# Newton steps of two tiles on GpSimd, and new places for the bound, two set-asides, the doubts and a high part

## The edit

Four Newton and shift steps of tiles (1, 0) and (1, 1) go from VectorE to GpSimd, ahead of its second `add_bias2`. The bound's product goes ahead of the first product of sample 1 on TensorE, and its copy from VectorE to ScalarE. `set_aside(1, 0)` goes forward on ScalarE, `set_aside(2, 1)` back on VectorE. `doubts` goes forward to behind `set_aside(1, 1)`, and with the column sums' bank read by then, the first half of the first product of layer 2 goes into that bank. The high part `g_high(1, 0)` goes from VectorE to GpSimd. `g_low(1, 1)` goes behind `hub_value(1)`, the outputs of sample 0 and `excess(1)` change places. All of these lines are in the diff; lines that stay are shown only beside them.

```diff
+    NORM_ON_POOL = TILES[2:4]
+    NORM_ON_DVE = tuple(tile for tile in TILES if tile not in NORM_ON_POOL)
...
-        def sem_per_tile(name):
-            return [[sem(f"{name}{n}_{k}") for k in range(KT)] for n in range(B)]
+        def sem_per_tile(name, first=0):
+            return [[sem(f"{name}{n}_{k}") for k in range(KT)] if n >= first else None for n in range(B)]
...
         s_norm = sem("norm_ready")
+        s_inverse = sem("inverse_std_ready")
+        s_norm_pool = sem("norm_ready_on_pool")
         s_warm = sem("table_loaded")
         s_h = sem_per_tile("h_ready")
-        s_hhi = sem_per_tile("h_hi_ready")
-        s_hlo = sem_per_tile("h_lo_ready")
+        s_hhi = sem_per_tile("h_hi_ready", 2)
+        s_hlo = sem_per_tile("h_lo_ready", 2)
         s_cs = sem("colsum_done")
...
                     ("gemm1_k1", 0, 0, 0), ("gemm1_k1", 0, 1, 1), ("colsum", 0, 1, KT),
-                    ("gemm1_k0", 1, 0, 2), ("bound_all",), ("gemm1_k1", 1, 0, 2), ("colsum", 1),
+                    ("bound_all",), ("gemm1_k0", 1, 0, 2), ("gemm1_k1", 1, 0, 2), ("colsum", 1),
                     ("gemm1_k0", 1, 1, 0), ("gemm1_k1", 1, 1, 0), ("colsum", 2), ("colsum", 3), ("sums",),
...
+        def in_colsum_bank(n, m, cols):
+            return (n, m) == GEMM2_ORDER[0] and cols.start == 0
...
+            if in_colsum_bank(n, m, cols):
+                return ps_cs[:, cols]
             if cols.stop - cols.start < HALF and cols.stop == N:
...
+            def norm(n, k):
+                y, t1, t2 = (nrm[:, n, z, k:k + 1] for z in range(3))
+                scale = rstd[:, n, k:k + 1]
+                pool.wait_ge(s_var, TURN[n, k] + 1)
+                pool.wait_ge(s_inverse, NORM_ON_POOL.index((n, k)) + 1)
+                link(pool.tensor_scalar(t1, meanvar[:, n, k, 1:2], EPS, y, ALU.add, ALU.mult))
+                link(pool.tensor_scalar(t2, t1, y, -0.5 * HS ** -2, ALU.mult, ALU.mult))
+                link(pool.tensor_scalar(scale, t2, 1.5, y, ALU.add, ALU.mult))
+                pool.tensor_scalar(nmr[:, n, k:k + 1], meanvar[:, n, k, 0:1], scale, -1.0, ALU.mult, ALU.mult
+                                   ).then_inc(s_norm_pool, 1)
...
+            def g_high(n, m):
+                pool.wait_ge(s_q8, KT)
+                pool.wait_ge(s_g[n][m], 1)
+                pool.tensor_scalar(g_split[:, n, 0, m], g_f32[:, n, m], 1.0, q8[:, n, m:m + 1], ALU.mult, ALU.add
+                                   ).then_inc(s_ghi[n][m], 1)
...
             add_bias2(0, 0)
+            for tile in NORM_ON_POOL:
+                norm(*tile)
             add_bias2(0, 1)
...
             set_hubs_f32(0, hubs[0])
+            g_high(1, 0)
             gather(pool, pool.tensor_copy, hubs[2], 2)
...
+            def bound_copy():
+                act.wait_ge(s_bound_all, 1)
+                nc.scalar.activation(setup[:, LARGEST, :], ps_bound, ACT.Copy).then_inc(s_large, 1)
...
-                act.wait_ge(s_norm, TURN[n, k] + 1)
+                if (n, k) in NORM_ON_POOL:
+                    act.wait_ge(s_norm_pool, NORM_ON_POOL.index((n, k)) + 1)
+                else:
+                    act.wait_ge(s_norm, NORM_ON_DVE.index((n, k)) + 1)
                 nc.scalar.activation(h_f32[:, n, k], x_sb[:, n, k], ACT.Relu,
...
             h_tile(1, 1)
+            bound_copy()
             set_aside(0, 0)
...
             h_tile(3, 1)
+            set_aside(1, 0)
             h_high(3, 0)
...
             h_high(3, 1)
-            set_aside(1, 0)
             q_values()
...
             g_high(1, 1)
+            excess(1)
             set_aside(3, 1)
             g_tile(2, 0)
-            excess(1)
             g_tile(2, 1)
...
-            def bound_copy():
-                dve.wait_ge(s_bound_all, 1)
-                V.tensor_copy(setup[:, LARGEST, :], ps_bound).then_inc(s_large, 1)
...
                 dve.wait_ge(s_std, TURN[n, k] + 1)
-                cn.mark(V.reciprocal(nrm[:, n, 0, k:k + 1], one(std, n, k)))
+                ins = V.reciprocal(nrm[:, n, 0, k:k + 1], one(std, n, k))
+                if (n, k) in NORM_ON_POOL:
+                    ins.then_inc(s_inverse, 1)
+                else:
+                    cn.mark(ins)
...
-            def g_high(n, m):
-                dve.wait_ge(s_q8, KT)
-                dve.wait_ge(s_g[n][m], 1)
-                V.tensor_scalar(g_split[:, n, 0, m], g_f32[:, n, m], q8[:, n, m:m + 1], None, ALU.add
-                                ).then_inc(s_ghi[n][m], 1)
...
                     bound_power()
-                newton_a(*tile)
-                if tile == TILES[4]:
-                    bound_copy()
+                if tile not in NORM_ON_POOL:
+                    newton_a(*tile)
                 bn_part(*then, 1)
-                newton_b(*tile)
+                if tile not in NORM_ON_POOL:
+                    newton_b(*tile)
                 if tile == TILES[3]:
...
                 bn_end(*then)
-                newton_c(*tile)
-                shift(*tile)
+                if tile not in NORM_ON_POOL:
+                    newton_c(*tile)
+                    shift(*tile)
                 if tile == TILES[2]:
...
             set_aside(1, 1)
+            doubts()
             bias1(0)
...
             hub_excess_of_mean(0)
-            set_aside(2, 1)
             add_q(0, 0)
...
             hub_value(0)
+            set_aside(2, 1)
             set_aside(3, 0)
             bias1(2)
-            g_high(1, 0)
             g_low(1, 0)
-            g_low(1, 1)
             hub_excess_of_mean(1)
             hub_value(1)
-            doubts()
-            output(0, 0, (0,))
+            g_low(1, 1)
+            output(0, 0)
+            output(0, 1, (0,))
             bias1(3)
-            output(0, 0, (1,))
             g_low(2, 0)
-            output(0, 1, (0,))
             g_low(2, 1)
...
-                unit_free("gemm2", n, m)
...
                 for cols in pieces(n, m):
+                    if in_colsum_bank(n, m, cols):
+                        pe.wait_ge(s_csread, NQ)
+                        pe.wait_ge(s_flagrows, 1)
+                    else:
+                        unit_free("gemm2", n, m)
                     if cols.stop - cols.start < HALF:
...
```

## The program it belongs to

```python
h = maximum(layernorm(x, axis=-1), 0)          # x: (32, 256, 1024), layernorm over the 1024
x = x + gnn(h, adj, b1, adj, b2)
# gnn, per sample, h seen as 1024 nodes with 256 features each:
fv  = h.mean over the 256 features             # one value per node
A   = adjacency: every node is joined to the nodes of rank 2 to 9 of fv (the 8 hubs),
      made symmetric, ones on the diagonal, rows divided by their degree
h1  = relu(A @ (h  @ adj.T + b1))
out =      A @ (h1 @ adj.T + b2)
```

## The kernel as it stood

| | |
|---|---|
| time, median of 3 runs | 73.74 us (73.44 to 73.89) |
| the profiled execution | 73.91 us, span of its slowest core 72.0 us |
| TensorE (PE) busy | 62.2 us, 86% of the span |
| VectorE (DVE) busy | 55.1 us, 77% |
| ScalarE (ACT) busy | 46.4 us, 64% |
| GpSimd (POOL) busy | 31.9 us, 44% |
| mean granted clock of TensorE, the 8 cores | 0.977 to 1.000 |

### Profiler output for the unedited kernel

One profiled execution on the slowest core, in us unless ns is written; L12 is line 12 of the kernel. 1 busy time (PEld: TensorE's weight loads), 2 busy tenths in 40 slices (PEclk: granted clock), 3 DMA queues, 4 the chain that ended last, 5 costly groups with the idle time before them and its releaser, 6 DMA issues.

```text
span 72.0 us, 1200 instructions; the slowest of 8 cores (71.0 to 72.0 us)
## 1 busy us (share of the span) xinstructions
PE 62.2 (86%) x306; PEld 31.1 (43%) x306; DVE 55.1 (77%) x165; ACT 46.4 (64%) x90; POOL 31.9 (44%) x98
## 2 busy tenths in 40 slices
PE   1999949999999999799699999996999699999200
PEld 1899824444243443273344434441443344447000
DVE  4735698999919998489568986979999999976400
ACT  1600266748584679989899499999999999100000
POOL 5000003787607999997940062386403995000000
PEclk9999999999999999999999999999999999999997
DMA  0698999994000000000000000000060680899830
GB/s 0 187 206 252 341 337 321 323 309 200 5 9 0 0 0 0 0 0 0 0 9 0 0 0 0 0 0 0 9 273 18 246 330 11 323 394 357 295 101 9
DMA packets 3169, 8.76 MB, mean 122 GB/s; under 512 B 340, under 2 KB 856, under 8 KB 3160
## 3 DMA queue, kind: packets, MB, share of 16 engines
q1 hardware_dynamic: 3008, 8.52, 34.7%
q10 hardware_dynamic: 152, 0.13, 0.5%
HBM read 4.46 MB, written 4.19 MB: 120 GB/s over the span
## 4 chain that ended last, share of the span: by engine, by line
PE 31%; ACT 23%; DVE 20%; issue 9%; DMA 7%; POOL 1%; SPq 1%; ACTq 0%; DVEq 0%; POOLq 0%
PE ps_ring L1203 15%; PE ps_ring L1176 13%; DMA x_sb<-x 7%; ACT g_f L577 6%; ACT h_f L544 5%; DVE stats L772 5%; ACT g_f L562 3%; DVE h_f L931 3%; PE ps_cs L1140 3%; DVE g_split L920 2%; ACT gt L595 2%; ACT fv L532 2%; ACT g_split L603 2%; POOL g_split L468 1%; ACT h_split L550 1%
## 5 line engine op out<-in xcount | busy, mean ns | idle before, releaser
L1203 PE MATMUL ps_ring<-g_split,w_t 128*128 128x512 f16 (+1 forms) x78 | 15.9, 362 | 1.2 <-POOL g_split L468 1.2
L772 DVE BATCH_NORM_STATS2 stats<-x_sb 128x6 f32<-128x512 f32 x16 | 10.8, 681 | 2.0 <-DMA x_sb<-x 2.0
L931 DVE SCALAR_TENSOR_TENSOR h_f<-ps_ring,sc,x_sb 128x512 f32<-128x512 f32 (+1 forms) x17 | 11.4, 707 | 1.1 <-PE ps_ring L1203 1.0
L1203 PEld LDWEIGHTS ps_ring<-g_split,w_t 128*128 128x128 f16 x78 | 7.5, 97 | 9.7 <-issue 2.0
L544 ACT ACTIVATE h_f<-x_sb,nmr,rstd 128x1024 f32<-128x1024 f32 x8 | 9.9, 1240 | 2.1 <-DVE nmr L805 1.8
L1176 PE MATMUL ps_ring<-h_split,w_t 128*128 128x512 f16 x48 | 10.7, 379 | 0.6 <-ACT g_f L562 0.6
L435 POOL TENSOR_TENSOR h_split<-h_f,h_split 128x1024 f16<-128x1024 f32 x4 | 8.5, 2129 | 0.6 <-ACT h_split L550 0.4
L538 ACT ACTIVATE std<-meanvar,eps_t 128x1 f32<-128x1 f32 x8 | 2.4, 294 | 9.6 <-DVE meanvar L777 9.5
L1176 PE MATMUL ps_ring<-h_f,w_raw 128*128 128x512 f32 x16 | 7.4, 603 | 1.0 <-ACT h_f L544 1.0
L577 ACT ACTIVATE g_f<-g_f,bq,sc 128x1024 f32<-128x1024 f32 x6 | 7.4, 1230 | 1.1 <-DVE bq L857 1.1
L1176 PE MATMUL ps_ring<-h_f,w_t 128*128 128x512 f32 x16 | 7.7, 612 | 0.0
(11 more groups left out here) (116 smaller groups left out, 88.5 us busy)
## 6 DMA issues: line engine op xcount, KB each, us to landing
x_sb<-x SPq DMA_DIRECT2D x7, 512.0 KB, 10.0
out<-h_f SPq DMA_DIRECT2D x6, 512.0 KB, 3.0
out<-h_f SPq DMA_DIRECT2D x3, 256.0 KB, 3.1
x_sb<-x SPq DMA_DIRECT2D x2, 256.0 KB, 4.4
adj_sb<-adj SPq DMA_DIRECT2D x1, 256.0 KB, 5.5
out<-h_f SPq DMA_DIRECT2D x1, 128.0 KB, 2.3
out<-h_f ACTq DMA_DIRECT2D x1, 128.0 KB, 3.1
bias_rows<-b ACTq DMA_DIRECT2D x2, 1.0 KB
```

The costliest lines, as they stand in the source:

```text
L772: c.mark(V.bn_stats(stats[:, n, k, hf], x_sb[:, n, k, hf * HALF:(hf + 1) * HALF]))
L931: V.scalar_tensor_tensor(result[:, n, m, cols], place(n, m, cols), sc2[:, m:m + 1], x_sb[:, n, m, cols], ALU.mult, ALU.add).then_inc(s_o[n ...
L1203: ins = MM(place(n, m, cols), w[:, m * P:(m + 1) * P], src[:, cols], start=z == 0, stop=z == len(terms) - 1)
```

## Measured

The kernel now needs 2.7% less time.

The changed kernel took 71.78 us (71.41 to 71.95) against 73.81 us before (73.44 to 73.95), a ratio of 0.9725 with a 95% interval of 0.9672 to 0.9779. The profiled execution took 71.73 us, with a span of 69.8 us on its slowest core, 2.2 us less than before.

The account below looks back on a forecast made before the run. TensorE was taken to bound the kernel; 73.74 less its four waits, 0.48, 0.57, 0.59 and 0.56 us, gives 71.54 us. With one wait expected back in part, the forecast was 71.8 us, range 71.2 to 72.9.

Parts of the forecast that it names:

- TensorE bounds the kernel, its four waits are about all there is to gain, 2.20 us: TensorE behind 29 us: waits of 0.48, 0.57, 0.59 and 0.56 us, 2.20 us together, its work staying as it is.
- one wait that comes back in part: TensorE: one of the four waits, not named, returns in part, so 71.8 us is forecast instead of 71.54.
- Each of the four waits that goes is worth its length: TensorE: 0.48, 0.57, 0.59 and 0.56 us are subtracted in full from 73.74 us, giving 71.54 us.
- VectorE's relief, the 1.52 us wait, the copy and eight Newton steps, lets the last tiles be normalised earlier, and the 0.48 us goes: VectorE loses some 3 us in all, so TensorE's 0.48 us wait for the last normalised tile goes.
- The hub columns of sample 1 are set near 48.2 us, TensorE arrives near 48.8: Layer 2, high part on GpSimd, second low part behind the hub value: columns ready before TensorE, its 0.59 us wait goes.
- The low parts of sample 2 end near 52.2 us, ahead of TensorE at 54.3: VectorE, doubts and an output less in its way: second low part ends near 52.2 instead of 53.75 us; 0.56 us goes.
- GpSimd gets some 2.4 us of Newton steps, and its later casts slip by about 0.6 us only: GpSimd's releasing queue: 2.4 us more work, mostly absorbed by 2.49 us of idling ahead of the scales.
- the way to a slower kernel that hung on this queue: GpSimd's queue slips 2.4 us, TensorE waits about 2.4 us at layer 2, near 74.0 us; slower by over 1%: 0.06.

## Looking back

### Why the prediction was right, and where its steps missed

The forecast was 71.8 us (71.2 to 72.9), the kernel took 71.78 us against 73.81. The main cause of the gain: TensorE waits in layer 2 for the hub columns, and these follow the ranking of the hubs through a chain on ScalarE, VectorE and GpSimd. The change made the ranking start 0.89 us earlier, as the column sums came earlier, and the way from there to TensorE's end 1.65 us shorter (34.11 to 32.46 us in the profiles). The moves that make the ranking earlier gave 0.67 us alone (73.01 against 73.68 us), those in the lists behind it 1.15 us alone (72.53 against 73.68 us). Times "from the mark" are counted from the start of the second group of sample 0's products on TensorE, the others from the start of the span.

- **TensorE bounds the kernel, its four waits are about all there is to gain, 2.20 us.** The size held (2.03 us measured, 2.2 us in span). The reason given was half of it: the waits fell by only 1.80 us, to 0.40. From the mark to its end TensorE's stretch became 2.54 us shorter: 0.20 us as the bound's product no longer cuts a group in two, 0.20 us beyond the wait at the column sums, 0.27 us beyond it ahead of layer 2, most of which is the bank of layer 2's first product, and 0.08 us at sample 2's hub columns. Start and end of the kernel gave 0.3 us back: the mark stood 0.19 us later, and from TensorE's end to the end of the span it took 5.14 us instead of 4.99. Two small misses cancelled, and so it was partly luck that the number came this near. The forecast had 0.26 us in it for one wait that comes back in part, without saying which; 0.40 us came back.
- **Each of the four waits that goes is worth its length.** This step failed. With only the moves of the bound, of the Newton steps and of `set_aside(1, 0)` the kernel took 73.01 us against 73.68: both waits of layer 1 were gone, 1.05 us, but 0.80 us came back in front of sample 0's hub columns, and the gain was 0.7 us. With `set_aside(1, 0)` alone put back, its 0.57 us wait returned and the kernel took 71.46 us, no more than with the whole change, as TensorE then came to sample 1's hub columns just when they were ready.
- **VectorE's relief, the 1.52 us wait, the copy and eight Newton steps, lets the last tiles be normalised earlier, and the 0.48 us goes.** The wait went, and the bound's moves did it: with the Newton steps back on VectorE the kernel took 71.61 us, with the ranking 0.15 us later. VectorE merely stood 1.34 instead of 2.28 us ahead of the column sums. With the Newton steps, `set_aside(1, 0)` and the high part all put back, the ranking wasn't later at all (16.96 against 16.99 us from the mark).
- **The hub columns of sample 1 are set near 48.2 us, TensorE arrives near 48.8.** The term that was mis-sized, at both ends: they were set at 48.57 us (47.52 + 1.05), and TensorE was there at 48.32 us, 0.40 us before it could start at 48.72. TensorE was earlier than its waits alone would make it, by the amounts above. The hub columns were held by VectorE's last low part, which ended at 47.17 us. Ahead of it VectorE had still waited 0.75 us for GpSimd's gather of sample 2 (0.86 us before the change), as the high part now stood ahead of that gather; the forecast had no such term. GpSimd's own gather of sample 3 took 2.05 us beside that low part, as it had taken 2.24 us before the change, but this held nothing: with the high part back on VectorE, the Newton steps and `set_aside(1, 0)` in their old places too, it took 1.04 us, and the hub columns were still begun 0.35 us behind the low part's end.
- **The low parts of sample 2 end near 52.2 us, ahead of TensorE at 54.3.** Held: 52.11 and 54.11 us. With doubts (and the first bank) put back TensorE waited 0.48 us there and ended 0.55 us later from the mark; the timed runs, 71.85 against 71.78 us, are too close to show it.
- **GpSimd gets some 2.4 us of Newton steps, and its later casts slip by about 0.6 us only.** The steps took 2.7 us in two chains (15.91 to 17.26 and 17.55 to 18.90 us). The first of the casts slipped by 1.1 us from the mark (9.77 to 10.90 us), the end of the last low part by 0.7 us (20.85 to 21.52 us). TensorE didn't wait for them, and the way to a slower kernel that hung on this queue stayed shut.
- The high part on GpSimd took 0.74 us off VectorE, but VectorE then waited 0.75 us for the gather behind it, instead of 0.27 us. Its share, with those of the Newton steps and `set_aside(1, 0)`, is 0.33 us in the traces, and with all three put back the kernel took 71.50 us.

In the Trainium skill, "Perfetto Trace Analysis", section Optimization Strategy, the advice is to find the gaps on the engine to be sped up and what releases each of them, and to make that release come sooner. The case agrees, with one limit that the runs give: a gap is worth its length only if no later release holds the engine, and putting 0.57 us back into an earlier one cost nothing here.

What stays open: of the 1.65 us, doubts and the bank account for 0.54 and the high part for at most 0.36. In the traces a large part of the rest lies with `set_aside(2, 1)`, 1.21 us on VectorE. Sample 0's hub columns are set 9.70 us behind the start of the ranking before the change, 9.73 us with the old lists of layer 2 kept, and 8.86 us with the whole change, in which this copy no longer stands ahead of them. That is read from the traces and wasn't tried alone; nor were excess(1) ahead of a set-aside, the second low part behind the hub value, the outputs' order, or the bound's product and its copy apart from each other.

### What to carry to other kernels

When an engine is busy 86% of the span and waits a few times, don't add its waits up: find the event that the last of them follows (here the ranking), and count how much earlier it comes and how much shorter the way from it is. Taking out a wait ahead of that may bring nothing, as it was with the 0.57 us of this kernel. When work moves from a busy engine to an idle one, subtract what the first then waits for the second: of the 0.74 us that the high part took off VectorE, 0.48 came back as a longer wait for the gather behind it. Whether the high part would do better behind that gather wasn't tried.

### What the runs showed of the hardware

A GpSimd copy took over six times its usual time while VectorE ran an operation with two tensors from SBUF. The view is the instructions of the gather's line, GpSimd, changed kernel: count, and shortest, median and longest duration in ns.

```profile
...
L336 POOL COPY hub_p<-g_f x24: 177/187/1197, 36.7 to 47.3; 128x2 f32 x24
```

The long one, 46.02 to 47.22 us, falls under VectorE's low part, 45.90 to 47.17 us; in the same way GpSimd's small subtraction at 49.67 us took 1.29 us beside a low part that began at 49.64, and 0.20 us at 48.84 us in the kernel with doubts back, where VectorE was writing outputs from PSUM at that time. By the Trainium skill, "SBUF — State Buffer", section SBUF: two separate sides, the two engines share a pair of ports under an exclusive lock, and a VectorE operation with two SBUF inputs holds it against a GpSimd operation that reads SBUF. These rows agree: the low part reads the tiles `g_f` and `g_split`, the outputs read only one tile from SBUF. The gather took 1.0 us longer by it (2.05 against 1.04 us), but the hub columns that TensorE waits for were begun 0.35 us behind the low part's end with the long gather and with the short one, so the kernel lost nothing that can be seen.

A stop of TensorE cost more than the wait that the profile names: 0.20 us more around a wait of 0.48 us (2.55 against 1.87 us), 0.24 us more around one of 0.40 us (7.51 us in the changed kernel against 6.87 us with `set_aside(1, 0)` back), and only 0.08 us more around one of 0.57 us (11.10 us with `set_aside(1, 0)` back against 10.45 us) and around one of 0.56 us (6.03 against 5.39 us). The ends of matmuls are modelled in the profile, so a part of this may be in how it counts. The mean granted clock was 0.994 and 1.000 of full speed, the 2.4 GHz level, in the profiled cores of the kernel before and of the changed one.

ScalarE's first copy of the gather, whose columns are given by registers loaded with the ranking's result, starts 1.15 us behind the end of FIND_INDEX8, before (34.12 to 35.27 us) and after the change (33.42 to 34.57 us).
